# Second attention, blocks 1 to 3: exponentials in groups of three chunks

## The chip, the cores and the metric

The program runs on all 8 cores of one Trainium2 chip. Each core works on one image of the batch, and no core exchanges data with another. The metric is the device time of the slowest core, in microseconds (us).

## The reference, cut to what matters

The reference applies four layers to an image of 64 channels and 64 x 64 = 4096 pixels. Layers 0, 1 and 3 are attentions over all 4096 pixels, and layer 2 is a pair of binarised convolutions. The change touches layer 1 alone, the second attention to run, the first being layer 0:

```python
q = einsum('oc,bcn->bon', Wq, xf) + bq       # 32 rows; k likewise, v has 64 rows
dist_sq = q_sq[:, :, None] + k_sq[:, None, :] - 2.0 * einsum('bcn,bcm->bnm', q, k)
similarity = exp(-dist_sq / (2.0 * sigma * sigma))
attention = softmax(similarity, axis=-1)
out = x + einsum('bnm,bcm->bnc', attention, v)
```

So every one of the 4096 x 4096 pairs goes through two exponentials, one for the similarity and one for the softmax. The softmax's sums are divided out at the end.

## The kernel before, in words

**Tiling.** An attention is cut into 4 blocks of 1024 queries (`BLOCK`) and, within a block, into 32 chunks of 128 keys (`CHUNKS`). One chunk of one block is a step, and the second attention has 128 steps. Keys lie on the partitions, and queries run along the free axis in two halves of 512, each of which fills one PSUM bank.

**One step of the second attention.** TensorE writes the scores of the chunk, two matmuls of 128 x 512, into two banks of `ps_s` (`score`, L968 to L1002; matmul L995). ScalarE takes the exponential of both banks in one instruction of 1024 elements into a slot of `sim` in SBUF (L828, the first exponential). For each pair of chunks it then takes the exponential of 2048 elements of `sim` into two slots of `probs` (`second_exp`, L802 to L808, the second exponential). `probs` has six slots of one chunk each. TensorE multiplies each chunk of `probs` with the values into `ps_o` (`weigh`, L1025; matmul L1044, four matmul records for each chunk).

**The softmax sums.** Each chunk also has to be added over its keys. For some chunks TensorE does this with a matmul against ones into `ps_d` (`add_up`, L1053 to L1059, the chunks in `TENSOR_CHUNKS`). The others are added elementwise into `sum_p` on GpSimd, named POOL in the profile (`pool_part_of_sums`, L645 to L663), or into `sum_v` on VectorE, named DVE (`vector_part_of_sums`, L1444 to L1458). At a block's end `denominators` (L1061) runs `sum_v` and `sum_p` through the same matmul, VectorE inverts the result (L1418), TensorE spreads the inverses over the rows (L1081), and VectorE multiplies and writes the block out (`divide`, L1420 to L1442). In blocks 1 to 3 of the second attention TensorE has chunks 10, 13, 16, 19, 22, 25, 28, 30 and 31, GpSimd has all the others, and VectorE has none.

**What sets the order.** The order is written out by hand. The program runs over slots, and in each slot every engine emits its part of the steps that are due there, in a fixed order. ScalarE emits in slot s the first exponential of step s and then, for even steps, the second exponential of the pair s-2, s-1. So its queue reads first, second, first, first, second, and a second exponential stands behind a first one on which it does not depend. TensorE emits in slot s the scores of step s and then the product of step s - `WEIGH_LAG`. GpSimd and VectorE add the chunks of steps s - `POOL_LAG` and s - `VECTOR_LAG`. Semaphores do the rest: the scores of a step wait for the first exponential that last read their banks (`into`), a second exponential waits for the products and sums that last read its `probs` slots (`free_probs`, L789 to L800), a product waits for its second exponential (`probs_done`).

**Block ends.** The last product of a block is followed by VectorE's copy of `ps_o` (`take_weighted`, L562 to L572, emitted `WEIGH_LAG` - 1 slots after the block's last step), and the first product of the next block waits for that copy. The denominators come 5 slots after the block's end (`DEN_LAG`), the spreading 3 slots after those. In the last block, `weigh` sums chunks 30 and 31 and runs the denominators before the last two products (L1027 to L1033).

Of the kernel before, what the change touches and what calls it, by code (L numbers as in the profile page):

```python
# [25 lines left out]
F32 = mybir.dt.float32  # L26
# [7 lines left out]
N = H * W  # L34
D = 32
P = 128
# [29 lines left out]
WEIGH_LAG = {0: 2, 1: 4, 3: 2}  # L66
# [8 lines left out]
def chunks_where(taken):  # L75
# [12 lines left out]
                 1: [[0, 2, 3, 5, 6, 7, 8, 15, 16]] + [[]] * (BLOCKS - 1),  # L88
# [77 lines left out]
def attention_step(slot, lag=0):  # L166

    for L in LAYERS:
        if 0 <= slot - lag - START[L] < STEPS:
            return L, slot - lag - START[L]  # L170
    return None

# [143 lines left out]
def program(nc, a_x, a_wall, a_fq, a_conv, a_convn, a_vec, a_cst, out):  # L316
    ctx = ExitStack()
    with ctx:
        def sb(name, shape, dt=F32):
            return ctx.enter_context(nc.sbuf_tensor(name, shape, dt))  # L320
# [48 lines left out]
        q = {L: sb(f"q_{L}", [P, N], F16) for L in (0, 1)}  # L369
        k = {L: sb(f"k_{L}", [P, N], F16) for L in (0, 1)}  # L370
# [20 lines left out]
        ps_s = ctx.enter_context(nc.psum_tensor("ps_s", [P, 4, HALF], F32))  # L391
        ps_m = ctx.enter_context(nc.psum_tensor("ps_m", [P, 2, HALF], F32))
# [15 lines left out]
        def probs_at(L, g):  # L408
            return (LAYERS.index(L) * STEPS + g) % PBUF

        def probs_of(L, g):
            return probs[:, probs_at(L, g), :]

# [102 lines left out]
        def probs_done(L, g):  # L516

            return (probs_ready[1], g // 2 + 1) if L == 1 else (probs_ready[L], 2 * (g + 1))
# [5 lines left out]
        def score_bank(L, g, t):  # L524

            return 2 * (g % 2) + t if L == 1 else (2 * g + t) % 3
# [171 lines left out]
        def _(act):  # L698
# [90 lines left out]
            def free_probs(L, g):  # L789

                n = LAYERS.index(L) * STEPS + g - PBUF
                if n < 0:
                    return
# [16 lines left out]

            act.wait_ge(vec_loaded, 16)
            act.wait_ge(cst_loaded, 16)
            act_copy(ident[:, :], cst[:, IDENT:IDENT + P]).then_inc(ident_ready, 1)
            for slot in range(SLOTS):
# [6 lines left out]
                if now:  # L821
                    L, g = now
                    if L == 1:
# [12 lines left out]
                if before and before[0] == 1 and before[1] % 2 == 0:  # L836
                    second_exp(before[1])
                for L in (0, 3):
                    take_weighted(act, act_copy, slot, L)
# [8 lines left out]
        def _(pe):  # L848
# [119 lines left out]
            def score(L, g):  # L968
                j, c = g // CHUNKS, g % CHUNKS
                if L == 1:  # L970
                    into(2 * (g % 2), 2 * (g % 2) + 1)
# [14 lines left out]
                for t in range(2):  # L986
# [9 lines left out]
                    if L == 1:  # L996
# [4 lines left out]
                if L == 1:  # L1001
                    mm.then_inc(scores_ready[1], 1)  # L1002
# [597 lines left out]
```

## Time and profile before

| | |
|---|---|
| Median of 3 runs | 922.2 us |
| All three runs | 865.83, 922.2, 928.17 us |
| The profiled execution: its time | 866.27 us |
| Its span on the slowest core (core 5) | 864.5 us |
| Spans of the 8 cores | 858.2 to 864.5 us |
| Mean granted TensorE clock of the cores | 0.951 to 0.962 |
| Busy in the span: TensorE, ScalarE, POOL, VectorE | 784.2, 599.0, 605.3, 529.5 us |

All rows below are from core 5. Busy time is what the profiler counts as an instruction in execution. Matmuls overlap in their pipeline, so TensorE's busy time is larger than the time that its work needs, and the distance from one start to the next tells more. Times of a timeline are in microseconds from the start of the span.

### The profile page before, as it was taken

How to read it: one execution, taken by the hardware profiler on the slowest of the kernel's cores; microseconds unless marked ns; L12 is line 12 of the kernel's file. 1: busy time of each engine (PE TensorE's matmuls, PEld its weight loads, DVE VectorE, ACT ScalarE, POOL GpSimd, SP SyncE). 2: the span in 40 equal slices, each digit the busy share in tenths (PEclk: the TensorE clock that was granted, in tenths of full speed). 3: DMA queues.
4: the chain of work that ended last, by engine and by line, in shares of the span. 5: the costliest groups of instructions: out<-in, count | busy, mean ns of one | idle time of the engine just before them, and what ended most of it. 6: DMA issues, size and time to landing. Idle time of an engine off the chain costs nothing.

```text
span 864.5 us, 13466 instructions; the slowest of 8 cores (858.2 to 864.5 us)
## 1 busy us (share of the span) xinstructions
PE 784.2 (91%) x5128; PEld 228.7 (26%) x5128; DVE 529.5 (61%) x755; ACT 599.0 (69%) x853; POOL 605.3 (70%) x355
## 2 busy tenths in 40 slices
PE   4789999999989979999999999866989999999997
PEld 1233333333333322222222211421222222222221
DVE  6767868768736656059230120576768788787397
ACT  1555666566677789999999999166646556656673
POOL 8605969969869966889899799100059588597595
PEclk8788999999999999999999999987569999999999
DMA  4100000000000000000000000000000000000000
GB/s 133 40 17 2 2 1 2 19 1 2 20 1 2 19 1 19 1 0 1 1 1 1 1 0 1 2 0 1 0 1 2 2 13 1 1 13 1 7 7 13
DMA packets 6113, 7.54 MB, mean 9 GB/s; under 512 B 1824, under 2 KB 4512, under 8 KB 6048
## 3 DMA queue, kind: packets, MB, share of 16 engines
q1 hardware_dynamic: 6048, 6.67, 2.8%
q8 instruction: 41, 0.67, 0.3%
q14 instruction: 24, 0.20, 0.1%
HBM read 2.86 MB, written 1.05 MB: 5 GB/s over the span
## 4 chain that ended last, share of the span: by engine, by line
PE 61%; DVE 12%; ACT 10%; issue 9%; POOL 7%; DMA 0%; ACTq 0%; DVEq 0%; SPq 0%; POOLq 0%
PE ps_o L1044 18%; PE ps_s L995 9%; PE ps_o L1020 9%; PE ps_m L1128 6%; POOL sum_p L663 5%; PE ps_d L1057 4%; DVE sum_v L1458 4%; ACT probs L808 4%; PE ps_s L1128 3%; ACT sim L828 2%; ACT probs L833 1%; PE ps_s L1104 1%; PE ps_s L1105 1%; PE ps_d L896 1%; DVE maxes L1197 1%
## 5 line engine op out<-in xcount | busy, mean ns | idle before, releaser
L663 POOL TENSOR_TENSOR sum_p<-sum_p,probs 128x1024 f32<-128x1024 f32 x199 | 490.6, 2466 | 49.5 <-ACT probs L833 26.4
L833 ACT ACTIVATE probs<-ps_s 128x512 f32<-128x512 f32 x512 | 276.5, 596 | 158.9 <-PE ps_s L995 139.9
L1044 PE MATMUL ps_o<-probs,values 128*64 128x512 f32 x1024 | 276.6, 619 | 13.9 <-ACT probs L808 9.6
L1197 DVE TENSOR_REDUCE maxes<-ps_m 128x1 f32<-128x512 f32 x252 | 167.6, 685 | 44.3 <-PE ps_m L1128 36.1
L995 PE MATMUL ps_s<-q,k 128*128 128x512 f16 x512 | 156.8, 387 | 3.8 <-ACT probs L833 2.9
L828 ACT ACTIVATE sim<-ps_s 128x1024 f32<-128x1024 f32 x128 | 130.0, 1093 | 6.7 <-PE ps_s L995 6.6
L808 ACT ACTIVATE probs<-sim 128x2048 f32<-128x2048 f32 x64 | 126.8, 1982 | 2.0 <-POOL sum_p L663 1.9
L1197 DVE TENSOR_REDUCE maxes<-ps_s 128x1 f32<-128x512 f32 x132 | 90.6, 686 | 33.7 <-PE ps_s L1128 23.4
L1128 PE MATMUL ps_m<-k,q 96*128 96x512 f16 (+1 forms) x252 | 87.5, 394 | 4.7 <-ACT q L818 3.0
L1020 PE MATMUL ps_o<-probs,values 128*32 128x256 f32 x1024 | 82.7, 394 | 1.8 <-ACT probs L833 1.5
L1458 DVE TENSOR_TENSOR sum_v<-sum_v,probs 128x1024 f32<-128x1024 f32 x32 | 72.7, 2272 | 15.9 <-ACT probs L808 8.7
L640 POOL TENSOR_SCALAR own<-own 128x8 f32<-128x8 f32 x8 | 1.6, 197 | 114.5 <-DVE own L1307 114.5
L572 DVE COPY unnorm<-ps_o 128x512 f32<-128x512 f32 x4 | 2.8, 692 | 127.6 <-PE ps_d L1057 83.5
L1044 PEld LDWEIGHTS ps_o<-probs,values 128*64 128x64 f32 x1024 | 51.2, 135 | 101.9 <-issue 60.2
L663 POOL TENSOR_TENSOR sum_p<-probs 128x1024 f32<-128x1024 f32 x12 | 29.3, 2440 | 62.4 <-ACT probs L833 47.2
L995 PEld LDWEIGHTS ps_s<-q,k 128*128 128x128 f16 x512 | 37.1, 98 | 119.4 <-issue 44.8
L995 PE MATMUL ps_s<-k,q 32*128 32x512 f16 x256 | 52.8, 390 | 1.6 <-ACT probs L833 1.6
L1128 PE MATMUL ps_s<-k,q 96*128 96x512 f16 (+1 forms) x132 | 51.9, 393 | 0.5 <-DVE maxes L1197 0.4
L1057 PE MATMUL ps_d<-probs,ones 128*32 128x256 f32 x624 | 49.4, 391 | 0.3 <-ACT probs L808 0.3
L1128 PEld LDWEIGHTS ps_m<-k,q 96*128 96x128 f16 (+1 forms) x252 | 21.0, 94 | 70.6 <-DVE maxes L1197 55.2
L1192 DVE CUSTOM_DVE_ANT_0 sim<-ps_s,sim 128x512 f32<-128x512 f32 x44 | 30.1, 691 | 11.9 <-ACT sim L787 10.4
L1020 PEld LDWEIGHTS ps_o<-probs,values 128*32 128x32 f32 x1024 | 20.4, 108 | 54.4 <-issue 41.2
(207 smaller groups left out, 699.7 us busy)
## 6 DMA issues: line engine op xcount, KB each, us to landing
xin<-in_x SPq DMA_DIRECT2D x4, 256.0 KB, 7.3
out<-x SPq DMA_DIRECT2D x4, 256.0 KB, 2.0
q<-high SPq DMA_DIRECT2D x28, 32.0 KB, 1.9
k<-high SPq DMA_DIRECT2D x28, 32.0 KB, 1.9
x<-in_convn SPq DMA_DIRECT2D x1, 576.0 KB, 9.2
q<-low SPq DMA_DIRECT2D x14, 32.0 KB, 1.9
k<-low SPq DMA_DIRECT2D x14, 32.0 KB, 1.9
wall<-in_wall SPq DMA_DIRECT2D x1, 416.0 KB, 6.5
```

The costliest lines, as they stand in the source:

```text
L663: tt(total[:, :], other, probs_of(L, g), ALU.add).then_inc(pool_sum[L], 1)
L808: act.activation(probs[:, to:to + 2, :], sim[:, at:at + 2, :], ACT.Exp).then_inc(probs_ready[1], 1)
L828: act.activation(sim[:, g % 4, :], s_tile(g), ACT.Exp).then_inc(sim_ready, 1)
L833: act.activation(probs_of(L, g)[:, bank(t)], landing(score_bank(L, g, t)), ACT.Exp)\
L995: mm = pe.matmul(ps_s[:, at, :], keys, queries, start=True, stop=True)
L1020: mm = pe.matmul(ps_o[D * a:D * (a + 1), col:col + width], left, right[:, a * width:(a + 1) * width], start=(c == 0 and n == 0), stop=(las ...
L1044: mm = pe.matmul(ps_o[half(t), :], values[L][:, c, :], probs_of(L, g)[:, bank(t)], start=(c == 0), stop=(c == CHUNKS - 1))
L1057: mm = pe.matmul(ps_d[D * a:D * (a + 1), 0:width], ones[:, 0:D], part[:, a * width:(a + 1) * width], start=start, stop=stop)
L1128: pe.matmul(landing(at), left, right, start=True, stop=True).then_inc(max_ready[L], 1)
L1192: dve.tensor_tensor_reduce(excess(i), landing(pair_banks(i)[0]), excess(i), 1.0, LEAST, ALU.add, ALU.max, maxes[:, at:at + 1]).then_inc(ma ...
L1197: dve.tensor_reduce(maxes[:, at:at + 1], landing(max_bank(L, i)), AX.X, ALU.max).then_inc(max_taken[L], 1)
L1458: tt(total, other, probs_of(L, g), ALU.add).then_inc(vector_sum[L], 1)
```

## The change

Blocks 1 to 3 of the second attention, 96 steps, work in groups of three steps (`GROUP`) instead of pairs.

- First exponentials: each reads three banks, 1536 elements, so that three steps take two instructions instead of three. For this the scores rotate through six banks, the four of `ps_s` and the two of `ps_m`, which are now one PSUM tensor `ps_sm`. The two first exponentials of a group are emitted in the slots of the group's second and third step.
- Second exponentials: one of 3072 elements for each group instead of one of 2048 for each pair. It is emitted in the slot after the group's third step, which has no first exponential. It waits for the second of the group's first exponentials.
- The similarities of a group lie in `sim` or, every other group, in the memory of layer 0's `q` and `k`, which are now one tensor `qk_0`.
- Products of the second attention, in all four blocks, come five steps behind the scores instead of four. VectorE's copy at a block's end moves with them by one slot.
- Chunks 1, 4 and 7 of each of the blocks 1 to 3 are added on VectorE instead of GpSimd: two additions for each block, and one more `add_up` in each block's denominators.
- Bookkeeping: the `probs` slots are numbered so that a group always has slots 0 to 2 or 3 to 5 (`probs_slot`), and a table says which step had a slot before (`USED_BEFORE`).

```diff
-WEIGH_LAG = {0: 2, 1: 4, 3: 2}
+WEIGH_LAG = {0: 2, 1: 5, 3: 2}
...
-                 1: [[0, 2, 3, 5, 6, 7, 8, 15, 16]] + [[]] * (BLOCKS - 1),
+                 1: [[0, 2, 3, 5, 6, 7, 8, 15, 16]] + [[1, 4, 7]] * (BLOCKS - 1),
...
+GROUP = 3
+WIDE_FROM = STEPS + CHUNKS
+WIDE_BANKS = (0, 1, 2, 3, 5, 6)
+
+def wide_step(L, g):
+    return g - CHUNKS if L == 1 and g >= CHUNKS else None
+
+def probs_slot(n):
+    return (n + (WIDE_FROM // PBUF * PBUF + PBUF - WIDE_FROM if n >= WIDE_FROM else 0)) % PBUF
...
+        def similarities(n):
+            flat = (sim[:, :, :].rearrange("p a b -> p (a b)"), qk_0[:, :].bitcast(F32))[n // 2 % 2]
+            return flat, n % 2 * GROUP * HALF
...
+            def first_wide_exp(n):
+                m = n // 2
+                act.wait_ge(probs_ready[1], CHUNKS // 2 + max(m - 1, 0))
+                act.wait_ge(scores_ready[1], CHUNKS + n + 1)
+                flat, at = similarities(n)
+                banks = ps_sm[:, GROUP * (n % 2):GROUP * (n % 2 + 1), :].rearrange("p a b -> p (a b)")
+                act.activation(flat[:, at:at + GROUP * HALF], banks, ACT.Exp).then_inc(sim_ready, 1)
+
+            def second_wide_exp(m):
+                g = CHUNKS + GROUP * m
+                for chunk in range(g, g + GROUP):
+                    free_probs(1, chunk)
+                act.wait_ge(sim_ready, CHUNKS + 2 * m + 2)
+                at = probs_at(1, g)
+                act.activation(probs[:, at:at + GROUP, :].rearrange("p a b -> p (a b)"), similarities(2 * m)[0][:, 0:GROUP * BLOCK], ACT.Exp)\
+                    .then_inc(probs_ready[1], 1)
...
-                    if L == 1:
+                    r = wide_step(L, g)
+                    if r is not None:
+                        if r % GROUP:
+                            first_wide_exp(2 * (r // GROUP) + r % GROUP - 1)
+                    elif L == 1:
...
-                if before and before[0] == 1 and before[1] % 2 == 0:
+                if before and wide_step(*before) is None and before[0] == 1 and before[1] % 2 == 0:
                     second_exp(before[1])
+                before = attention_step(slot, GROUP)
+                if before and wide_step(*before) is not None and wide_step(*before) % GROUP == 0:
+                    second_wide_exp(wide_step(*before) // GROUP)
...
-                    if L != 1:
+                    if L != 1 or r is not None:
                         into(at)
-                    mm = pe.matmul(ps_s[:, at, :], keys, queries, start=True, stop=True)
-                    if L == 1:
+                    mm = pe.matmul(landing(at), keys, queries, start=True, stop=True)
+                    if r is not None:
+                        n = (2 * r + t) // GROUP
+                        reader[at] = (sim_ready, CHUNKS + n + 1)
+                        if (2 * r + t) % GROUP == GROUP - 1:
+                            mm.then_inc(scores_ready[1], 1)
+                    elif L == 1:
                         reader[at] = (sim_ready, g + 1)
```

## Rows read from the trace of the kernel before

**Rows 1.** Page, busy tenths in 40 equal slices of the span (21.6 us each).

```profile
ACT  1555666566677789999999999166646556656673
PEclk8788999999999999999999999987569999999999
```

**Rows 2.** Groups by line and shape, 354 to 541 us: busy us, mean ns | idle us.

```profile
L663 POOL TENSOR_TENSOR sum_p<-sum_p,probs 128x1024 f32<-128x1024 f32 x66 | 158.7, 2404 | 10.2 <-ACT probs L808 5.4
...
L828 ACT ACTIVATE sim<-ps_s 128x1024 f32<-128x1024 f32 x101 | 103.3, 1110 | 2.5 <-PE ps_s L995 2.4
```

**Rows 3.** Timeline of ScalarE, undisturbed: start us, duration us, line, tiles, count.

```profile
439.00 1.90 ACT L808 ACTIVATE probs<-sim 128x2048 f32<-128x2048 f32 x1
440.81 1.93 ACT L828 ACTIVATE sim<-ps_s 128x1024 f32<-128x1024 f32 x2
442.61 1.93 ACT L808 ACTIVATE probs<-sim 128x2048 f32<-128x2048 f32 x1
```

**Rows 4.** Line L833, exponential of one bank: duration ns minimum/median/maximum.

```profile
L833 ACT ACTIVATE probs<-ps_s x512: 591/597/642, 68.5 to 853.6; 128x512 f32<-128x512 f32 x171
```

**Rows 5.** Timeline of ScalarE, the last two exponentials of the second attention.

```profile
539.49 1.22 ACT L828 ACTIVATE sim<-ps_s 128x1024 f32<-128x1024 f32 x1
...
540.82 1.91 ACT L808 ACTIVATE probs<-sim 128x2048 f32<-128x2048 f32 x1
```

**Rows 6.** Timeline of TensorE, undisturbed steps, the last two with a sum.

```profile
440.48 0.60 PE L995 MATMUL ps_s<-q,k 128*128 128x512 f16 x2
...
441.01 1.08 PE L1044 MATMUL ps_o<-probs,values 128*64 128x512 f32 x4
...
442.02 0.60 PE L995 MATMUL ps_s<-q,k 128*128 128x512 f16 x2
...
449.22 0.64 PE L1057 MATMUL ps_d<-probs,ones 128*32 128x256 f32 x8
...
449.79 0.61 PE L995 MATMUL ps_s<-q,k 128*128 128x512 f16 x2
```

**Rows 7.** Timeline of ScalarE, end of block 0 and first steps of block 1.

```profile
362.15 2.00 ACT L828 ACTIVATE sim<-ps_s 128x1024 f32<-128x1024 f32 x2
...
369.37 2.19 ACT L828 ACTIVATE sim<-ps_s 128x1024 f32<-128x1024 f32 x2
371.46 1.90 ACT L808 ACTIVATE probs<-sim 128x2048 f32<-128x2048 f32 x1
373.26 1.02 ACT L828 ACTIVATE sim<-ps_s 128x1024 f32<-128x1024 f32 x1
...
376.06 1.90 ACT L808 ACTIVATE probs<-sim 128x2048 f32<-128x2048 f32 x1
377.86 1.02 ACT L828 ACTIVATE sim<-ps_s 128x1024 f32<-128x1024 f32 x1
...
380.02 1.90 ACT L808 ACTIVATE probs<-sim 128x2048 f32<-128x2048 f32 x1
```

**Rows 8.** Timeline of TensorE, first steps of block 2; in brackets idle time before.

```profile
430.30 1.08 PE L1044 MATMUL ps_o<-probs,values 128*64 128x512 f32 x4 [0.47 <-DVE unnorm L572]
...
432.85 0.64 PE L1057 MATMUL ps_d<-sum_p,ones 128*32 128x256 f32 x8
...
436.42 1.03 PE L1081 MATMUL ps_d<-inverses,cst 128*64 128x256 f32 x8
```

**Rows 9.** Timeline, VectorE and GpSimd additions released by the same second exponential.

```profile
314.55 1.23 DVE L1458 TENSOR_TENSOR sum_v<-sum_v,probs 128x1024 f32<-128x1024 f32 x1 [0.36 <-ACT probs L808]
314.58 3.40 POOL L663 TENSOR_TENSOR sum_p<-probs 128x1024 f32<-128x1024 f32 x1 [3.86 <-ACT probs L808]
```

**Rows 10.** Timeline, the end of the second attention.

```profile
542.78 1.07 PE L1057 MATMUL ps_d<-probs,ones 128*32 128x256 f32 x16 [0.28 <-ACT probs L808]
...
543.74 0.64 PE L1057 MATMUL ps_d<-sum_p,ones 128*32 128x256 f32 x8
...
546.40 0.69 DVE L572 COPY unnorm<-ps_o 128x512 f32<-128x512 f32 x1 [44.06 <-PE ps_o L1044]
```

More of the change, by code:

```diff
@@ L171, in attention_step @@
     return None
+GROUP = 3
[5 more added lines that the diff above has]
+    return (n + (WIDE_FROM // PBUF * PBUF + PBUF - WIDE_FROM if n >= WIDE_FROM else 0)) % PBUF
+USED_BEFORE, last_in = {}, {}
+for n in range(len(LAYERS) * STEPS):
+    USED_BEFORE[n] = last_in.get(probs_slot(n))
+    last_in[probs_slot(n)] = n
 def block_number(L, j):
@@ L367, in program @@
         evens = unnorm[:, :].bitcast(F16)
-        q = {L: sb(f"q_{L}", [P, N], F16) for L in (0, 1)}
-        k = {L: sb(f"k_{L}", [P, N], F16) for L in (0, 1)}
+        qk_0 = sb("qk_0", [P, 2 * N], F16)
+        q = {0: qk_0[:, 0:N], 1: sb("q_1", [P, N], F16)}
+        k = {0: qk_0[:, N:2 * N], 1: sb("k_1", [P, N], F16)}
         values = {L: sb(f"values_{L}", [P, CHUNKS, C]) for L in (0, 1)}
@@ L389, in program @@
         padded = [sb(f"padded{i}", [P, PAD_ROWS, PAD_COLS], BF16) for i in range(2)]
-        ps_s = ctx.enter_context(nc.psum_tensor("ps_s", [P, 4, HALF], F32))
-        ps_m = ctx.enter_context(nc.psum_tensor("ps_m", [P, 2, HALF], F32))
+        ps_sm = ctx.enter_context(nc.psum_tensor("ps_sm", [P, 6, HALF], F32))
+        ps_s, ps_m = ps_sm[:, 0:4, :], ps_sm[:, 4:6, :]
         ps_o = ctx.enter_context(nc.psum_tensor("ps_o", [P, HALF], F32))
@@ L516, in probs_done @@
         def probs_done(L, g):
-            return (probs_ready[1], g // 2 + 1) if L == 1 else (probs_ready[L], 2 * (g + 1))
+            if L != 1:
+                return probs_ready[L], 2 * (g + 1)
+            r = wide_step(L, g)
+            return probs_ready[1], g // 2 + 1 if r is None else CHUNKS // 2 + r // GROUP + 1
         def max_bank(L, i):
@@ L524, in score_bank @@
         def score_bank(L, g, t):
+            if wide_step(L, g) is not None:
+                return WIDE_BANKS[(2 * wide_step(L, g) + t) % len(WIDE_BANKS)]
             return 2 * (g % 2) + t if L == 1 else (2 * g + t) % 3
@@ L789, in free_probs @@
             def free_probs(L, g):
-                n = LAYERS.index(L) * STEPS + g - PBUF
-                if n < 0:
+                n = USED_BEFORE[LAYERS.index(L) * STEPS + g]
+                if n is None:
                     return
@@ L822, in _ @@
                     L, g = now
-                    if L == 1:
+                    r = wide_step(L, g)
+                    if r is not None:
+                        if r % GROUP:
+                            first_wide_exp(2 * (r // GROUP) + r % GROUP - 1)
+                    elif L == 1:
                         if g >= 4:
@@ L969, in score @@
                 j, c = g // CHUNKS, g % CHUNKS
-                if L == 1:
+                r = wide_step(L, g)
+                if L == 1 and r is None:
                     into(2 * (g % 2), 2 * (g % 2) + 1)
@@ L1000, in score @@
                         reader[at] = (probs_ready[L], 2 * g + t + 1)
-                if L == 1:
+                if L == 1 and r is None:
                     mm.then_inc(scores_ready[1], 1)
```

3 lines of the change are left out of this document (1 added, 2 removed).

## The prediction

> **What bounds the kernel now.** I read the page's slices first. ScalarE's digit is 9 in the slices that hold the second attention's blocks 1 to 3, and TensorE's granted clock there is at 9 tenths or more of its upper level, 2.4 GHz [rows 1]. Next come the groups of that stretch by line: the first exponential (L828) idles 2.5 us over 101 instructions, while POOL's additions are busy 158.7 us of 187, at 2.40 us each [rows 2]. So ScalarE sets the pace and POOL has room. The timeline gives the pace: a second exponential starts at 439.00, the next at 442.61, with two first ones from 440.81 between them [rows 3]. A pair of steps takes 3.61 us, 1.80 for the second exponential and 0.90 for each first one. TensorE needs 1.54 us for a step without a sum (scores 0.53, product 1.01), and a sum adds 0.57 [rows 6]. A pair with one sum takes it 3.65 us, a pair without 3.08. It is close behind ScalarE and overtakes it only where extra work comes in.
>
> That happens after each block's end. In block 1 the ScalarE steps from 369.37, 373.26 and 377.86 to the next second exponential take 2.09, 2.80 and 2.16 us instead of 1.81 [rows 7], 1.6 us lost. The whole stretch, from the last first exponential of block 0 (362.15, rows 7) to the end of the last second one (540.82 + 1.91 = 542.73, rows 5), is 180.6 us. It holds 97 first exponentials (87.7 us at 0.904) and 49 second ones (48 steps of 1.80 and a last duration of 1.91, 88.3), and 0.4 us of a wait at the end that I come to. That leaves 4.1 us of block ends, 1.6 in block 1 and some 1.25 in each of the other two.
>
> **Fewer, wider exponentials.** The element rate first. One bank takes 0.597 us [rows 4], two banks 1.02 [rows 7], so 512 more elements cost 0.427. Three banks then last 1.45 us and take a step of 0.904 + 0.427 = 1.33; the wide second exponential takes 1.80 + 2 x 0.427 = 2.65 and lasts 2.76. These forms stand nowhere in the trace. The lower end is this extrapolation; the upper end is plain proportion, 1.36 and 2.70, as if nothing fixed were saved. I take the lower, since the rows show a fixed part; the upper would cost 0.1 us for each of 32 groups, 3.2 us. Three steps take 1.5 x 3.61 = 5.41 us now. Two steps of 1.33 and one of 2.65 are 5.31, a gain of 0.10 per group or 3.2 us. The Trainium skill (ScalarE: Activation LUTs, What ACT_TABLE_LOAD costs) gives 93 ns of each back-to-back instruction as fixed; with 1.5 instructions fewer in three steps that would be an estimated 0.14 us per group, 4.5 us in all, somewhat more than the rows give.
>
> **The wait of ScalarE on itself.** Against this stands the order. Now a second exponential has an independent first one in front of it, so it enters while that one drains: the step after a first exponential is 0.90 although it lasts 1.02. In the changed order the second exponential stands directly behind the first one whose output it reads. The trace has this case once, in the last two instructions of the stage: the first exponential ends at 539.49 + 1.22 = 540.71, and the second starts at 540.82, 0.11 later [rows 5]. With a wide one of 1.45 the step becomes 1.45 + 0.11 = 1.57 instead of 1.33, in every group. A group is then 1.33 + 1.57 + 2.65 = 5.55 us, and the gain has become a loss of 0.14. The stretch, started at the same first exponential, becomes 1.13 (it and its wait) + 1.80 + 32 x 5.55 + 0.10 (the last one's drain) = 180.6 us before any stall. That equals the time now, which includes 4.1 us of stalls.
>
> **Five steps behind.** This costs no instruction. It lets the last scores of a group be issued ahead of the first product of the group before, so that the trip second exponential, products, scores, first exponential, second exponential spans two groups. From the rows it takes 0.1 + 1.01 + 0.53 + 1.58 + 0.53 + 1.01 + 0.53 + 0.1 + 1.45 + 0.1 + 2.76 = 9.7 us, against two groups of 11.1. TensorE's own work is 5.2 us in a group with a sum, 4.6 without, against 5.55. ScalarE stays the bound in the steady state.
>
> **Block ends.** TensorE's extra work is: two sums in a row (chunks 30 and 31), the wait for VectorE's copy (0.47 idle), now two sums of 0.57 (POOL's, and VectorE's which is new), and the spreading of about 0.9 [rows 6, 8]. Lay it out from the start of the second exponential of chunks 27 to 29: product 30 starts at 8.4 us, product 31 with its sum ends at 12.1, the copy lets product 0 start at 13.2, both denominator sums end at 15.3, the next scores at 15.9. ScalarE would want those scores at 15.1, so it loses about 0.9 with the hand-over. After that TensorE gains 0.9 us a group until chunk 10, and the spreading is absorbed. So I take 0.9 at each of three ends, 2.7 us; none to 1.6 [rows 7] is possible. In block 1 the first wide second exponential has a wait of its own: it needs the slot of block 0's chunk 30, whose product now stands behind scores that wait for the first wide exponential. That is some 0.8 us and lies under the same 0.9.
>
> **Three chunks on VectorE.** POOL loses three additions a block and was not the bound, so this gains nothing directly. VectorE gets two additions. The one for chunks 1 and 4 starts when the second exponential of chunk 4's group ends, and the next but one group's slots hang on it: 2.8 us later the following second exponential wants the slot of chunk 1. The addition takes 1.23 us where it started 0.03 before POOL's, which then took 3.40 instead of 2.40 [rows 2, 9]. Covered, by 1.4 us. In block 3 POOL's addition of chunks 0 and 2 starts at the same moment, ends after 3.5 us, and is 0.8 late; the block-end stall of that same group hides it. The addition for chunk 7 is queued behind the block's division and has over 8 us. No DMA and no work of SP moves.
>
> **The end of the stage.** The last second exponential now holds chunks 29, 30 and 31 instead of 30 and 31. After it come one more product (1.01), the added sum of VectorE (0.57), and POOL's addition of chunk 29, which lay beside the exponential before and now ends 2.5 us after it, about when TensorE is ready. Now 3.7 us pass from 542.73 to VectorE's copy at 546.40 [rows 5, 10]; I add 1.01 + 0.57, 1.6 us. Bounds: 1.0, if the sum is hidden, and 2.6, if POOL comes a microsecond late.
>
> **Sum.** Exponentials and their waits 180.6, stalls 2.7, against 180.6: +2.7. End of the stage: +1.6. The profiled execution took 866.3 us (span 864.5 and 1.8 around it), so the forecast is 870.6, 0.5% more. The median of the runs shown, 922.2, lies 56 us above this execution, and the lowest run, 865.8, agrees with it; the sum is for an execution like the profiled one.
>
> **Rivals.** First, ScalarE does not pay for the wait on itself, because the wide first exponential's output is released early enough. For: nothing in steady rows, only that [rows 5] is a single case after a long backlog. Against: it shows start after end. It gives 32 x 0.24 = 7.6 us less, 863; with the block ends gone as well, 860. Chance 0.22.
>
> Second, POOL takes its turn ahead of VectorE. In [rows 9] VectorE was ahead by 0.03 us, and one waited for the other's whole instruction. If POOL goes first, VectorE's addition ends 0.1 + 2.4 + 1.1 = 3.6 us after its release, 0.8 past the 2.8, in three blocks, and the stall falls before the block end's is over: 2.4 more, 873. The Trainium skill (SBUF — State Buffer, the shared port pair) states this rule: whichever starts first holds the pair for its whole instruction; the pair of rows agrees, with 3.40 beside 1.23. Chance 0.12.
>
> Third, TensorE becomes the bound, well on the slow side. It decides where its 5.2 us per group pass 5.55, a granted clock below 0.94 in this stretch. Digits of 8 and 7 stand in [rows 1] where TensorE had idled, and its waits now come once a group instead of twice. At 0.85 a group is 6.1 us, 0.55 x 32 = 18 us more, 888. Against: it shows 9 through this stage now. Chance 0.05.
>
> **Numbers.** Forecast 870.6 with chance 0.59; around it 866 to 876 by the bounds (no stall and a short end: 4 less; proportional exponentials and long stalls: 5 more). Two per cent, 17 us, is about what a measurement of this kernel can tell from no change. ScalarE's pure gain cannot reach that, so faster by more is 0.01, for what I overlook; slower by more is 0.06, the third rival and a little; the rest, 0.93, is within. The range, 861 to 878, takes in the second rival and most of the first.
>
> **What would show it.** In the changed profile: wide first exponentials of 1.45 us and second ones of 2.76 (proportion: 1.5 and 2.85); a second exponential starting about 1.57 after the first ahead of it, and 5.55 from one second to the next. If that is 5.3, the wait on itself is free and the forecast is too high. Idle ScalarE time released by scores three times, about 0.9 each; VectorE's first addition of a block near 1.2 us. If second exponentials wait for POOL or VectorE in many groups, or TensorE's clock digit falls below 9, the forecast is too low.

## The result, and the profile after

The changed kernel takes 874.34 us (median of 6 runs, 873.47 to 898.93), the kernel before 894.02 us (median of 6, 864.39 to 941.16). The ratio is 1.0097, with a 95% interval of 1.0080 to 1.0115; it compares undisturbed runs alone, which the two medians do not. On the profiled execution's 866.27 us it is +8.4 us. The forecast was +4.3. The profiled execution of the changed kernel took 875.84 us, with a span of 873.9 us on core 1.

Where the time went is seen by cutting the span of each core at the same events in both traces and taking the mean over the 8 cores (us; each difference is taken before rounding, so sums differ by up to 0.2):

| stretch | before | after | difference |
|---|---|---|---|
| start to the first first-exponential of the second attention | 295.9 | 296.6 | +0.7 |
| block 0, to its last first-exponential | 63.2 | 64.0 | +0.7 |
| from there to the end of the last second exponential (blocks 1 to 3) | 180.5 | 184.1 | +3.6 |
| from there to VectorE's copy of the last block | 3.7 | 6.4 | +2.7 |
| copy to the last division | 3.6 | 3.6 | 0 |
| division to layer 2's first ScalarE work | 12.1 | 12.8 | +0.6 |
| layer 2 up to layer 3's first exponential | 71.1 | 71.2 | +0.2 |
| layer 3 to the end | 231.2 | 231.7 | +0.4 |
| whole span | 861.4 | 870.4 | +9.1 |

The forecast had +2.7 in the third row, +1.6 in the fourth and nothing in the others. The stretch from the start to block 0 is not touched by the change; its mean lies between 295.8 and 297.0 us in the profiles of the kernels below, so its 0.7 us cannot be told from chance.

The slices of the page, which answer [rows 1]:

```profile
ACT  2455656666687788999999999065646566656673
PEclk9798999999999989999999999887559999999999
```

ScalarE has the same nines. TensorE's granted clock, in tenths of its upper level of 2.4 GHz, still shows 9 in blocks 1 to 3. Its 8 in the slice that begins at 306 us lies in block 0, where the kernel before has 9. A digit is a mean over 21.8 us, too coarse for what happened at the stretch's two ends.

The groups by line, from 366 to 541 us (busy us, mean ns | idle us), which answer [rows 2]:

```profile
L695 POOL TENSOR_TENSOR sum_p<-sum_p,probs 128x1024 f32<-128x1024 f32 x52 | 130.7, 2513 | 18.0 <-ACT probs L859 15.3
...
L850 ACT ACTIVATE sim<-ps_sm 128x1536 f32<-128x1536 f32 x32 | 44.5, 1438 | 0.7 <-PE ps_sm L1054 0.6
L859 ACT ACTIVATE probs<-sim 128x3072 f32<-128x3072 f32 x16 | 44.2, 2764 | 3.2 <-PE ps_d L1121 1.5
```

The wide instructions last 1.44 and 2.76 us, as extrapolated (1.45 and 2.76). POOL's additions are busy 131 of 175 us, where they were busy 159 of 187. The timeline of ScalarE on core 1 in the steady state, which answers [rows 3]:

```profile
395.74 1.44 ACT L850 ACTIVATE qk<-ps_sm 128x1536 f32<-128x1536 f32 x1
397.29 2.77 ACT L859 ACTIVATE probs<-qk 128x3072 f32<-128x3072 f32 x1
399.96 2.77 ACT L850 ACTIVATE sim<-ps_sm 128x1536 f32<-128x1536 f32 x2
402.85 2.77 ACT L859 ACTIVATE probs<-sim 128x3072 f32<-128x3072 f32 x1
```

From one second exponential to the next it is 402.85 - 397.29 = 5.56 us (forecast 5.55). The second exponential starts 1.55 us after the first one ahead of it, 0.11 after that one's end; the forecast was 1.57. The step behind it is 399.96 - 397.29 = 2.67.

What ScalarE waited for between 366 and 541 us, on core 1 (us in total, times, longest):

```profile
ACT probs L859 <- PE ps_d L1121: 1.5, 1, 1.5
ACT probs L859 <- DVE sum_v L1522: 0.7, 1, 0.7
ACT sim L850 <- PE ps_sm L1054: 0.6, 1, 0.6
ACT qk L850 <- PE ps_sm L1054: 0.3, 1, 0.3
```

Four waits, all at block ends. These figures count from the end of the instruction before; against the usual step the losses are 1.39, 0.62, 0.75 and 0.37 us, 3.1 in all.

The end of the stage, TensorE and the copy on VectorE on core 1, answering [rows 10]:

```profile
546.30 1.97 PE L1108 MATMUL ps_o<-probs,values 128*64 128x512 f32 x4 [2.19 <-ACT probs L859]
548.21 1.65 PE L1121 MATMUL ps_d<-probs,ones 128*32 128x256 f32 x16
...
552.70 0.69 DVE L604 COPY unnorm<-ps_o 128x512 f32<-128x512 f32 x1 [47.14 <-PE ps_o L1108]
```

and the same place on core 5:

```profile
546.38 1.08 PE L1108 MATMUL ps_o<-probs,values 128*64 128x512 f32 x4 [2.19 <-ACT probs L859]
547.39 1.07 PE L1121 MATMUL ps_d<-probs,ones 128*32 128x256 f32 x16
```

Both cores wait 2.19 us for the last wide second exponential. On core 1 the four matmuls behind the wait then take 1.97 us, on core 5 1.08. The next rows give busy time by stretch (length, busy time of TensorE, weight loads, VectorE, ScalarE and POOL, then the granted clock, the DMA share and GB/s), first on core 1, then on core 5:

```profile
546.30:549.70 3.40, 3.40 (x24) 1.03 (x28) 0.00 (x0) 0.00 (x0) 2.35 (x1) 0.54 0.00 0
```

```profile
546.30:549.70 3.40, 3.32 (x38) 1.23 (x40) 0.00 (x0) 0.03 (x1) 2.36 (x1) 1.00 0.00 0
```

Core 1 works at about the lower level, 1.2 GHz (0.54 of 2.4), through this stretch, and core 5 at the upper one. From the end of the last second exponential to the copy core 1 takes 6.4 us, six more cores 6.5 to 6.6, and core 5 takes 5.2.

Block 0 has the same thing. What TensorE waited for there on core 1, before and then after:

```profile
PE ps_o L1044 <- ACT probs L808: 2.9, 3, 2.1
PE ps_o L1044 <- issue: 1.2, 1, 1.2
PE ps_s L995 <- ACT sim L828: 0.7, 1, 0.7
```

```profile
PE ps_d L925 <- POOL x L633: 2.3, 1, 2.3
PE ps_d L962 <- DVE k L1458: 1.5, 1, 1.5
PE ps_sm L1054 <- ACT sim L883: 0.9, 2, 0.7
```

The waits for probabilities are gone, which is what lag 5 does, and waits for the rows of layer 1's keys and for a part of x stand in their place. The timeline and the stretch of the changed kernel show what follows them:

```profile
306.84 1.77 PE L1108 MATMUL ps_o<-probs,values 128*64 128x512 f32 x4
```

```profile
305.70:309.00 3.30, 3.10 (x16) 0.68 (x16) 1.39 (x2) 3.30 (x4) 2.79 (x5) 0.71 0.00 0
```

Four products of 1.08 us take 1.77, at a granted clock of 0.71. Before, no core's clock fell within block 0 after its first microsecond; after, it falls once on all eight, some 9 us into the block, and a second time on five (cores 1, 2, 3, 5 and 6), some 26 us into it. The second fall goes with the wait for the part of x. It is 2.3 us on those five cores and 0.7 on the other three, as here on core 1 and then on core 0:

```profile
323.63 1.50 PE L925 MATMUL ps_d<-x,wall 64*64 64x512 f32 x4 [2.31 <-POOL x L633]
```

```profile
323.34 1.08 PE L925 MATMUL ps_d<-x,wall 64*64 64x512 f32 x4 [0.69 <-POOL x L633]
```

Block 0 takes 63.8 to 65.4 us on the five cores and 63.1 to 63.2 on the three. The clock can also be low at the block's very start. That is not of the change: it met seven cores before (63.2 to 63.6 us, and 62.0 on the eighth) and five after. Between cores that are alike in this, the second fall and its wait go with about 2 us, and without them block 0 is no longer than before. So the mean, +0.7 us, hides two kinds of cores.

### The profile page after: what moved, and what is told of

Read it like the earlier page. It is cut to its first block, busy times and chain, and to the rows that moved or that the text cites. A ratio compares the mean times of both kernels' runs of the same rounds, so it can differ in the third digit from the quotient of the medians.

```text
span 873.9 us, 13427 instructions; the slowest of 8 cores (867.2 to 873.9 us)
## 1 busy us (share of the span) xinstructions
PE 794.0 (91%) x5152; PEld 231.0 (26%) x5152; DVE 536.7 (61%) x761; ACT 599.0 (69%) x805; POOL 588.9 (67%) x346
## 4 chain that ended last, share of the span: by engine, by line
PE 59%; DVE 13%; ACT 12%; POOL 8%; issue 7%; DMA 0%; ACTq 0%; SPq 0%; DVEq 0%; POOLq 0%
PE ps_o L1108 17%; PE ps_sm L1192 10%; PE ps_sm L1054 9%; PE ps_o L1084 8%; POOL sum_p L695 5%; PE ps_d L1121 5%; DVE sum_v L1522 4%; ACT probs L859 3%; ACT sim L850 2%; ACT qk L850 2%; PE ps_sm L1168 1%; PE ps_sm L1169 1%; ACT probs L888 1%; PE ps_sm L1172 1%; DVE sim L1256 1%
## 5 line engine op out<-in xcount | busy, mean ns | idle before, releaser
L695 POOL TENSOR_TENSOR sum_p<-sum_p,probs 128x1024 f32<-128x1024 f32 x190 | 473.6, 2492 | 63.1 <-ACT probs L888 28.0
L888 ACT ACTIVATE probs<-ps_sm 128x512 f32<-128x512 f32 x512 | 276.4, 596 | 162.0 <-PE ps_sm L1054 142.1
L1261 DVE TENSOR_REDUCE maxes<-ps_sm 128x1 f32<-128x512 f32 x384 | 247.7, 686 | 80.7 <-PE ps_sm L1192 79.0
L1054 PE MATMUL ps_sm<-qk 128*128 128x512 f16 (+1 forms) x512 | 133.1, 392 | 3.0 <-ACT probs L888 2.8
L1192 PE MATMUL ps_sm<-qk 96*128 96x512 f16 (+1 forms) x384 | 119.4, 397 | 5.1 <-ACT qk L869 3.0
L1054 PE MATMUL ps_sm<-q,k 128*128 128x512 f16 x256 | 78.2, 388 | 6.5 <-ACT sim L850 2.1
L1108 PEld LDWEIGHTS ps_o<-probs,values 128*64 128x64 f32 x1024 | 51.7, 136 | 97.0 <-issue 63.8
L1256 DVE CUSTOM_DVE_ANT_0 sim<-ps_sm,sim 128x512 f32<-128x512 f32 x64 | 43.6, 692 | 18.6 <-ACT sim L819 14.4
L859 ACT ACTIVATE probs<-sim 128x3072 f32<-128x3072 f32 x16 | 44.2, 2764 | 3.2 <-PE ps_d L1121 1.5
L859 ACT ACTIVATE probs<-qk 128x3072 f32<-128x3072 f32 x16 | 44.2, 2764 | 2.4 <-DVE sum_v L1522 0.7
L850 ACT ACTIVATE sim<-ps_sm 128x1536 f32<-128x1536 f32 x32 | 44.5, 1438 | 0.7 <-PE ps_sm L1054 0.6
L850 ACT ACTIVATE qk<-ps_sm 128x1536 f32<-128x1536 f32 x32 | 44.5, 1438 | 0.3 <-PE ps_sm L1054 0.3
```

The source lines that it names most:

```text
L695: tt(total[:, :], other, probs_of(L, g), ALU.add).then_inc(pool_sum[L], 1)
L850: act.activation(flat[:, at:at + GROUP * HALF], banks, ACT.Exp).then_inc(sim_ready, 1)
L859: act.activation(probs[:, at:at + GROUP, :].rearrange("p a b -> p (a b)"), similarities(2 * m)[0][:, 0:GROUP * BLOCK], ACT.Exp)\
L888: act.activation(probs_of(L, g)[:, bank(t)], landing(score_bank(L, g, t)), ACT.Exp)\
L1054: mm = pe.matmul(landing(at), keys, queries, start=True, stop=True)
L1108: mm = pe.matmul(ps_o[half(t), :], values[L][:, c, :], probs_of(L, g)[:, bank(t)], start=(c == 0), stop=(c == CHUNKS - 1))
```

## The experiments

The theory after the result: the steady loss is ScalarE's wait on itself, as forecast; what the forecast missed is one wait at the passage from block 0, and the lower clock behind TensorE's new waits. The rival: the excess is work and waits that the change brings (VectorE's additions and sum, POOL's last addition, lag 5), and the clock only goes with it. Each ratio is against the kernel before, run on the same chip in the same set; its medians there were 866.58, 865.67 and 865.49 us.

**1. Keep TensorE at work while it waits at the end of the stage.** In the changed kernel, ahead of the products in TensorE's slot loop, ten matmuls on zeros whose result nobody reads:

```diff
+                if slot == MIDDLE + 2:
+                    warm(10)
```

> The changed kernel with 10 matmuls on zeros added on TensorE while it waits for the last second exponential (step 125's product stands behind them); their output is read by nobody. Clock theory: the last wait of 2.2 us lets TensorE's granted clock fall to its lower level for 3.4 us on 7 of 8 cores, and the products and sums after it run at half speed. With TensorE busy through the wait the clock stays up there, so from the end of the last second exponential to VectorE's copy 5.2 us pass instead of 6.6 on every core, the low stretches at about 545 and 555 us are gone, and the kernel takes 871 to 872.5 instead of 874.3. Work theory (the end is long because of the third product and POOL's addition alone): 6.6 us stay, and the time is the same or 0.1 us longer.

Timeline of TensorE:

```profile
544.34 2.33 PE L918 MATMUL ps_sm<-nothing 128*128 128x512 f16 x10
546.60 1.08 PE L1108 MATMUL ps_o<-probs,values 128*64 128x512 f32 x4
```

The last exponential to the copy takes 5.2 us on all eight cores, where seven took 6.4 to 6.6. So up to 1.4 us of this stretch, 1.2 in the mean, is the clock, and 5.2 - 3.7 = 1.5 us is the added work, forecast at 1.6. The whole takes 871.52 us, ratio 1.0070 [1.0049, 1.0092]; against 1.0097 the intervals overlap, so the gain is read from the stretch alone. On five cores the clock now falls some 8 us behind the last exponential, where TensorE waits for the inverses, and the copy to the division takes up to 4.5 us there instead of 3.6.

**2. Lag 4 in block 0, 5 in the others.**

```diff
+FIRST_LAG = {1: 4}
...
+def weigh_lag(L, g):
+    return FIRST_LAG.get(L, WEIGH_LAG[L]) if g < CHUNKS else WEIGH_LAG[L]
```

> The changed kernel with products four steps behind in block 0 of the second attention, as before the change, and five in blocks 1 to 3. Lag theory: five steps in block 0 leave TensorE idle at about 304 and 321 us, its granted clock falls there twice for 3.4 us, and block 0 takes 63.1 to 65.4 us from first exponential 0 to first exponential 31 instead of 62.0 to 63.5; also the first wide second exponential waits 1.4 us for the product of block 0's chunk 30. So here the two low stretches are gone, block 0 is back at 62 to 63.5 us, the 1.4 us are under 0.2, and the kernel is 1.5 to 2.5 us faster than the changed one (872 to 873). Rival: the low stretches there come by chance; then only the 1.4 us go, and the time is 873 to 873.5.

What ScalarE waited for in blocks 1 to 3, and block 0's stretch on core 2:

```profile
ACT probs L871 <- DVE sum_v L1534: 0.7, 1, 0.7
ACT sim L862 <- PE ps_sm L1066: 0.6, 1, 0.6
ACT qk L862 <- PE ps_sm L1066: 0.3, 1, 0.3
```

```profile
298.30:360.10 61.80, 56.88 (x328) 15.55 (x316) 26.20 (x28) 56.26 (x48) 45.55 (x37) 1.00 0.03 7
```

The wait of 1.5 us for chunk 30's sum is gone, and the stretch is 182.8 us instead of 184.1. Block 0 takes 62.5 us in the mean (62.0 to 63.2) instead of 64.0. The clock does not fall in it on this core; on cores 1 and 4 it falls once behind the block's start, and on none a second time. The whole takes 869.39, 1.0049 [1.0030, 1.0067], an interval below that of the changed kernel: what the stage lost ahead of its end beyond the forecast goes away with lag 4 in block 0. The gain is larger than the 1.5 to 2.5 us expected, in part by chance, since the end of the stage, which this edit leaves as it was, is 0.9 us shorter in the mean. There, six cores take 5.2 us and two 6.6, although both kinds wait 2.19 us:

```profile
541.56 1.68 PE L1120 MATMUL ps_o<-probs,values 128*64 128x512 f32 x4 [2.19 <-ACT probs L871]
```

```profile
543.17 1.08 PE L1120 MATMUL ps_o<-probs,values 128*64 128x512 f32 x4 [2.19 <-ACT probs L871]
```

The first is core 1, the second core 0. An equal wait lowers the clock on one core and not on the other; what decides it is not settled here.

**3. Lag 5 alone, in the kernel before.**

```diff
-WEIGH_LAG = {0: 2, 1: 4, 3: 2}
+WEIGH_LAG = {0: 2, 1: 5, 3: 2}
```

> The kernel before the change with products of the second attention five steps behind instead of four, and nothing else changed. Lag theory: block 0 takes 63 to 65.4 us on most cores instead of 62.0 to 63.5, with granted clock stretches at the lower level at about 305 and 322 us, blocks 1 to 3 stay within 0.5 us of 180.5, and the kernel takes 867.5 to 869. Rival, the lag is harmless alone and costs only together with the wide exponentials: 865.5 to 867 and no new low stretches in block 0.

TensorE in block 0:

```profile
302.93 0.23 PE L904 MATMUL ps_d<-ident,own_parts 128*32 128x128 f16 x1 [1.50 <-DVE k L1394]
...
304.07 1.52 PE L1044 MATMUL ps_o<-probs,values 128*64 128x512 f32 x4
```

The wait for the keys' rows and the slow products behind it come on every core, so lag 5 brings them by itself. But block 0 takes 62.8 us in the mean, not longer than the 63.2 of before, and blocks 1 to 3 take 180.4. By cores the price shows: the long wait for the part of x, 2.3 us, and the second fall come on cores 0 and 5 alone, where block 0 takes 63.8 us, against 61.7 to 61.8 on the three other cores whose clock was not low at the block's start. The first fall by itself costs nothing that shows. No core has the second one in the nine kernels here with lag 4 in block 0. Why some cores wait 2.3 us and others 0.7, and how much of the 2 us is the wait and how much the clock, is not settled. The whole is 868.61, 1.0026 [1.0013, 1.0040]; the loss lies behind the stage, where four cores need 12.6 to 14.2 us from the division to layer 2's first ScalarE work instead of 12.1. That is not lag 5's alone, as experiment 4, with lag 4, shows it too (13.2 us in the mean).

**4. The wait on itself, alone, in the kernel before.** The second exponential is emitted ahead of the next first one:

```diff
+                before = attention_step(slot, 2)
+                if before and before[0] == 1 and before[1] % 2 == 0:
+                    second_exp(before[1])
                 now = attention_step(slot)
...
-                before = attention_step(slot, 2)
-                if before and before[0] == 1 and before[1] % 2 == 0:
-                    second_exp(before[1])
```

> The kernel before the change, with each second exponential of the second attention emitted ahead of the next first exponential instead of behind it, so that it stands directly behind the one that it reads. Theory of ScalarE's wait on itself: the step from the last first exponential of a pair to the second one rises from 0.904 to 1.13 us, the pair from 3.61 to 3.84, and 48 pairs in blocks 1 to 3 cost 10 to 11 us more, less up to 2 that block ends give back, and up to 3 more in block 0: 873 to 878. Rival, that wait is a matter of a long backlog at the end of the stage only: the pair stays at 3.61 and the time at 865 to 867.

Timeline of ScalarE:

```profile
442.37 1.91 ACT L808 ACTIVATE probs<-sim 128x2048 f32<-128x2048 f32 x1
444.19 1.92 ACT L831 ACTIVATE sim<-ps_s 128x1024 f32<-128x1024 f32 x2
446.22 1.91 ACT L808 ACTIVATE probs<-sim 128x2048 f32<-128x2048 f32 x1
```

A pair takes 446.22 - 442.37 = 3.85 us instead of 3.61 [rows 3]. The two first exponentials with the wait behind them take 2.03 us, 0.90 and 1.13. The order of two instructions costs 0.24 us for each pair, 11.5 us over 48 pairs, of which 7.3 arrive in the stretch (187.8 us instead of 180.5). The rest, 4.2 us, is about what block ends cost before, 4.1 us by the prediction's reading; ScalarE's waits for scores there, 2.4 us in the trace of before, are all gone. That is more than the 2 us that had been expected to come back. The whole takes 874.19, 1.0105 [1.0085, 1.0126].

**5. Take the wait out of the changed kernel by order.** The second exponential comes behind the next group's first first-exponential, with products seven steps behind (four in block 0):

```diff
-WEIGH_LAG = {0: 2, 1: 5, 3: 2}
+WEIGH_LAG = {0: 2, 1: 7, 3: 2}
...
-DEN_LAG = {1: 5, 3: 5}
+DEN_LAG = {1: 7, 3: 5}
...
-                before = attention_step(slot, GROUP)
+                before = attention_step(slot, GROUP + 1)
```

> The changed kernel with each wide second exponential emitted behind the next group's first first exponential, so that it no longer stands directly behind the one that it reads; for TensorE to have that group's scores in time, products are seven steps behind in blocks 1 to 3 (four in block 0) and denominators seven slots after a block. Theory of ScalarE's wait on itself: the step before a second exponential falls from 1.555 to about 1.33 us, a group from 5.556 to 5.32, the 32 groups and their block ends from 184.1 to 176 or 177 us, and the kernel takes 866 to 869. Rival, the wide forms cost 1.555 whatever stands between (the price of a change of the source from PSUM to SBUF): the group stays at 5.55 and the time at 872 to 875. Rival, TensorE's round trip: ScalarE waits for scores in most groups and nothing is gained.

Timeline of ScalarE:

```profile
406.70 2.76 ACT L871 ACTIVATE probs<-sim 128x3072 f32<-128x3072 f32 x1
409.36 1.45 ACT L862 ACTIVATE qk<-ps_sm 128x1536 f32<-128x1536 f32 x1
411.00 1.45 ACT L862 ACTIVATE sim<-ps_sm 128x1536 f32<-128x1536 f32 x1 [0.20 <-PE ps_sm L1066]
```

TensorE in the same group, and what ScalarE waited for from 366 to 555 us:

```profile
405.52 0.39 PE L1066 MATMUL ps_sm<-q,k 128*128 128x512 f16 x1 [0.26 <-ACT sim L862]
```

```profile
ACT sim L862 <- PE ps_sm L1066: 9.7, 7, 6.4
ACT qk L862 <- PE ps_sm L1066: 8.5, 10, 2.3
```

The wait on itself is gone: the exponential ahead starts at 405.36, and 406.70 - 405.36 is 1.34 us. So it is the place directly behind that costs, and not the change from a first to a second exponential. But ScalarE waits for scores, 18 us in all, and the stretch is 193.9 to 194.6 us. The whole is 881.98, 1.0189 [1.0158, 1.0220]; what was expected of it missed. In the steady state each of the two engines now waits for the other: TensorE 0.26 us until a first exponential has read the banks, ScalarE 0.20 until the scores stand in them, and two groups take 10.98 us where the exponentials alone would take 10.7. Some 16 of the 18 us lie at block ends and in the steps behind them. There TensorE itself stands still, for 4.5 us up to 447.6 us, until VectorE's inverses are there, and its clock falls on all eight cores at the ends of blocks 0 and 1. As the edit moves products and denominators too, this run does not tell the cost of the order from that of the lags.

**6. Split the last wide second exponential into three of one chunk** (on top of experiment 2; the counts that follow from it are left out).

```diff
+                if m == LAST_GROUP:
+                    for i in range(GROUP):
+                        act.activation(probs[:, at + i, :], similarities(2 * m)[0][:, i * BLOCK:(i + 1) * BLOCK], ACT.Exp)\
+                            .then_inc(probs_ready[1], 1)
```

> The changed kernel with products four steps behind in block 0, and the last wide second exponential of the second attention split in three of one chunk each. Clock theory: TensorE then idles under 1.5 us ahead of the last products instead of 2.2, so no low stretch begins at about 543 us on any core; POOL's addition of chunk 29 and that chunk's product come 1.8 us earlier, and from the end of the last second exponential to VectorE's copy 3.6 to 4.0 us pass instead of 5.2 or 6.6. Splitting costs ScalarE 0.2 us. The kernel takes 867 to 868.5 against 869.4 for the same without the split. Rival, the end is long by TensorE's own work: 5.0 us stay, and the time is 869 to 870.

TensorE in the tail, and POOL's last addition as the wait that is left:

```profile
540.56 1.08 PE L1126 MATMUL ps_o<-probs,values 128*64 128x512 f32 x4 [0.48 <-ACT probs L874]
...
544.11 0.64 PE L1139 MATMUL ps_d<-sum_p,ones 128*32 128x256 f32 x8 [0.58 <-POOL sum_p L708]
```

TensorE now waits 0.48 us where it waited 2.19; the end takes 4.3 us on all cores (3.6 to 4.0 had been expected), and none falls to the lower clock in it; on three cores the copy to the division then takes 4.5 us instead of 3.6. The whole takes 868.04, 1.0032 [1.0021, 1.0043].

**7. Each wide second exponential in two of 1536 elements** (on top of experiment 2; the counts that follow from it are left out). The first of them reads only the output of the group's first first-exponential, which is not the instruction directly ahead.

```diff
+                for h, chunks in ((0, (g, g + 1)), (1, (g + 2,))):
...
+                    act.wait_ge(sim_ready, CHUNKS + 2 * m + h + 1)
+                    act.activation(flat[:, h * width:(h + 1) * width], similarities(2 * m)[0][:, h * width:(h + 1) * width], ACT.Exp)\
+                        .then_inc(probs_ready[1], 1)
```

> The changed kernel with products four steps behind in block 0, and every wide second exponential cut into two of 1536 elements, the first of which reads only what the first of the group's first exponentials wrote. ScalarE then never stands directly behind what it reads. Theory of the wait on itself: a group is 2 x 1.33 + 2 x 1.37 = 5.41 us instead of 5.556 although it has one instruction more; the stretch of 182.8 us falls to 178 to 179; the first chunk of a group is ready 1.4 us earlier, so the end takes under 4.5 us; the kernel takes 863 to 866. Rival, the number of instructions decides and the wait is something that they share: a group is 5.65 us, the stretch 186, the time 871 to 873. Rival, TensorE is the bound at 5.2 to 5.5 us per group: ScalarE waits for scores, 867 to 869.

Timeline of ScalarE:

```profile
400.56 2.85 ACT L862 ACTIVATE qk<-ps_sm 128x1536 f32<-128x1536 f32 x2
403.23 2.93 ACT L873 ACTIVATE probs<-qk 128x1536 f32<-128x1536 f32 x2
405.97 2.87 ACT L862 ACTIVATE sim<-ps_sm 128x1536 f32<-128x1536 f32 x2
```

A group takes 405.97 - 400.56 = 5.41 us instead of 5.56, with one instruction more. The stretch is 178.5 us, 2.1 less than in the kernel before, and the end 4.0. The whole is 864.97, 0.9992 [0.9982, 1.0002]: a tie. In the mean over the cores block 0 gains 0.5 us against before and blocks 1 to 3 gain 2.1; the end costs 0.3 more, the copy to the division 0.3, the way from there to layer 3 0.7, and layer 3 0.7. So 2.0 of the 2.6 us gained are gone again behind the exponentials, and the start, which no edit touches, happened to be 1.0 longer in this execution.

**8. No chunks on VectorE** (on top of experiment 2).

```diff
-                 1: [[0, 2, 3, 5, 6, 7, 8, 15, 16]] + [[1, 4, 7]] * (BLOCKS - 1),
+                 1: [[0, 2, 3, 5, 6, 7, 8, 15, 16]] + [[]] * (BLOCKS - 1),
```

> The changed kernel with products four steps behind in block 0, and no chunk of blocks 1 to 3 on VectorE: POOL adds chunks 1, 4 and 7 as before the change. Theory that VectorE's part buys the slots: in the first ten chunks of a block POOL then has 3 x 2.44 = 7.3 us in a group of 5.56, so ScalarE waits for POOL's additions in each block, 2 to 4 us a block, while the extra denominator sum (0.57 us) is gone; 872 to 879. Rival, VectorE's part is the cost (its sum in TensorE's block end, its turn on the shared port): the block ends lose 0.2 instead of 0.75 and 1.0 us, and the time is 867.5 to 869.

What ScalarE waited for most in blocks 1 to 3:

```profile
ACT probs L871 <- POOL sum_p L707: 6.5, 4, 1.9
```

Where VectorE takes its chunks ScalarE waits for none of POOL's additions; without them it waits 6.5 us, and the stretch is 187.4 to 187.7 us instead of 182.8. The whole takes 875.52, 1.0115 [1.0096, 1.0135]. The wide groups need three `probs` slots at once, and POOL by itself does not free them in time.

**9 and 10. Keep the clock up behind the stage as well** (on top of experiment 7): ten more matmuls on zeros behind the products of the last slots; and, on top of that, block denominators one slot later.

```diff
+                if slot == MIDDLE + 4:
+                    warm(10)
```

```diff
-DEN_LAG = {1: 5, 3: 5}
+DEN_LAG = {1: 6, 3: 5}
```

> The halves kernel with 10 matmuls on zeros on TensorE behind the last product of the second attention, where it waits 3.1 us for VectorE's copy and inverses; their output is read by nobody. Clock theory: the low stretch that begins at about 545 us on all but one core does not begin there, the spreading and the mixing after it are 0.3 to 0.7 us shorter, and the later low stretches come fewer or later; the time is 863.5 to 864.5 against 865.0, and the kernel before is passed by 0.1 to 0.3%. Rival, the low stretch only moves to the next wait: 864.8 to 865.5.

> The halves_warm kernel with denominators six slots after a block's end instead of five, so that both denominator sums no longer stand in the same slot as the first product behind VectorE's copy. In halves ScalarE loses 1.1 us at the ends of blocks 1 and 2 each to scores that come late. Theory of the block ends (wait for the copy 0.5, two sums 1.14 in one slot): with the scores of one more step between them the loss is 0.3 to 0.7 each, the stretch 177 to 178 instead of 178.4, the time 0.5 to 1.3 us under halves_warm. Rival, the products' round trip only carries the delay one slot on: the same within 0.3 us.

The first takes 865.43, 0.9996 [0.9987, 1.0005], the second 865.60, 1.0002 [0.9991, 1.0012]. Both expectations missed, and their rivals came about. On core 7 the granted clock in the wait for the inverses, in experiment 7 and then with the added matmuls:

```profile
543.00:546.00 3.00, 2.13 (x10) 0.76 (x11) 1.42 (x2) 0.00 (x0) 0.00 (x0) 0.75 0.00 0
```

```profile
543.00:546.00 3.00, 2.74 (x14) 0.98 (x14) 2.36 (x2) 0.00 (x0) 0.00 (x0) 1.00 0.00 0
```

The fall there is gone on all eight cores, and the copy to the division is back at 3.6 us. But layer 2, which took 70.9 to 72.1 us on the cores of experiment 7, takes 71.7 to 73.6 with the added matmuls alone. The 0.5 us gained in the mean ahead of layer 2 are lost again there (0.9). The later denominators leave the stretch at 178.7 us.

## Why the prediction missed by half

The sign and the steady state were right; the size was half of what was measured, and a part of it came in block 0 and behind the stage, where the sum had nothing.

- **Wide exponentials.** 1.44 and 2.76 us, steps of 1.33 and 2.67 (forecast 1.33 and 2.65). Right.
- **The wait of ScalarE on itself.** 1.55 us for a step forecast at 1.57 (its terms, 1.45 and 0.11, add up to 1.56), and a group of 5.56 for 5.55. The single case in [rows 5] was the rule, and experiment 4 shows the same price in the kernel before. The first rival, 863 us, falls by it. Experiment 7 shows that 178.5 us was to be had in the stretch without this wait.
- **Block ends.** Forecast 0.9 at each of three, 2.7 us; measured 1.39, 0.75 and 0.99, 3.1 us. The mis-sized term is the first. The prediction saw that the first wide exponential waits for block 0's chunk 30, priced it at 0.8 and let it lie under the same 0.9; it was a stall of its own, of 1.4 us, and what released it was the chunk's sum, which stands behind the product and takes 0.6 us more. Of the remaining 0.5 us of the stretch's +3.6, 0.2 lie in the first steps and 0.2 in 32 groups at 0.006 each.
- **Three chunks on VectorE.** Their first addition takes 1.23 us in blocks 1 and 2, as forecast. In block 3 it does not:

```profile
494.75 1.76 DVE L1482 RECIPROCAL inverses<-ps_d 128x256 f32<-128x256 f32 x1 [2.29 <-PE ps_d L1121]
496.42 2.43 DVE L1522 TENSOR_TENSOR sum_v<-probs 128x1024 f32<-128x1024 f32 x1
```

  The timeline of VectorE in the changed kernel: the addition stands behind the block's reciprocal, while POOL's addition had started at 495.40 and held on to 497.77. VectorE's ends 2.43 us after its start instead of 1.23, and a second exponential waits 0.6 us for it. That is the second rival, POOL ahead of VectorE, in one block of three, though by another way: VectorE came 1.0 us late because of its reciprocal. The prediction had POOL's addition start with VectorE's there. The Trainium skill (SBUF — State Buffer, the shared port pair) states that whichever of the two starts first holds the pair for its whole instruction; the durations here agree. What the prediction did not ask is what the chunks buy: it held that POOL was not the bound, true of the kernel before, but experiment 8 shows that with wide groups POOL would cost 4.7 us.
- **Five steps behind "costs no instruction".** It costs none, but this is the step that failed first: the lag was priced in blocks 1 to 3 and put at nothing in block 0, which it also moves. There it puts TensorE in front of waits that the old order had covered with other work. On five cores one of these waits is 2.3 us long, the clock falls behind it, and block 0 takes about 2 us more, 0.7 in the mean over all cores. Experiment 3 shows the same with lag 5 alone, on two cores. Together with the wide exponentials the same lag makes the stall of 1.4 us at the passage to block 1, which goes when block 0 has lag 4 (experiment 2) and does not come with lag 5 alone (experiment 3, 180.4 us).
- **The end of the stage.** Forecast +1.6 within 1.0 to 2.6; measured +2.7 in the mean. The work is +1.5, as core 5 and experiment 1 show. The rest is the clock, and this is the other step that failed, as the end was priced by its work alone: one wide exponential keeps TensorE waiting for 2.19 us, where the wait of the kernel before was 0.28 [rows 10], and on seven cores the products behind it run at the lower level. The third rival had asked about the clock, but only in the steady stage, where it does stay up. The Trainium skill (TensorE: Matmul & The Clock Gate, Part 1) states that the array runs at half its rate after it has stood idle; the rows of cores 1 and 5 agree on the two levels, 0.54 and 1.00, but the wait was 2.19 us on both.
- **Behind the stage** nothing was forecast, and 1.2 us came. On four cores (1, 2, 3 and 6) the clock falls at the last division, and the way to layer 2's first ScalarE work takes 12.7 to 14.1 us instead of 12.1. The like comes in experiments 3 and 4, without the wide exponentials, and experiments 9 and 10 show that this part answers to no single wait, so what of the change brings it stays open. The start's +0.7 lies ahead of the change and is left unexplained.

## What to carry to other kernels

Before making instructions wider, ask what stands between a producer and its consumer on the same engine: here the wider form removed a fixed part and the lost filler cost more, and only a cut that left each instruction independent of the one directly ahead (experiment 7) brought a gain in the stage, which the whole kernel did not keep. A wide last instruction also keeps the next engine waiting for all of it, so price the wait by what that engine's clock does afterwards as well as by its length, and price a change of lag in every block that it moves. A fall of the clock that is filled in one place may come back at the next wait, so look at the whole span before counting it.

## What the runs showed of the hardware

- An exponential that waits for the one directly ahead starts 0.11 us after that one's end, where an independent one starts about as much before it: steps of 1.13 against 0.90 us for 1024 elements, and of 1.55 against 1.33 for 1536.
- The second exponentials, which read SBUF, take longer than the first ones, which read PSUM: for the same 1536 elements a step is 1.37 against 1.33 us (experiment 7). With 2.67 us for 3072 elements and 0.90 for 1024, the fixed part is an estimated 0.08 against 0.05 us.
- Waits of the same 2.19 us lowered TensorE's clock on some cores and not on others (experiment 2, cores 0 and 1), and four matmul records of 1.08 us then took between 1.68 and 1.97.
